# Three experts computed for all tokens in token order, five from dispatched rows

## The edit

Experts 5 and 6 are worked out for all 2048 tokens in token order, in eight chunks of 512 tokens (`whole_unit`, `whole_down`), while GpSimd writes the rows; expert 7 is worked out in the same way after the five dispatched experts 0 to 4. The input of these three is the normalised rows themselves, turned once by TensorE and split. Their output is added to `x1` right from PSUM, with a gate that is zero for each token that did not choose the expert. There are five windows in place of eight, the rows of the three experts are not written, and `late` is gone.

```diff
...
+    GAP = 2
+    NE = E - GAP - 1
+    WHOLE = [NE + w for w in range(GAP + 1)]
...
+    def weights_of(p):
+        return WHOLE[p] if p < GAP else WHOLE[GAP] if p == NE + GAP else p - GAP
...
+            for p in range(2, 4):
+                sp.wait_ge(S["w_first_ok"], p - 1)
+                load_in(p)
...
+            for w in range(GAP):
+                sp.wait_ge(S["whole_out"], G * (w + 1))
+                load_out(2 + w)
+            for e in range(2, NE + 1):
+                if e < NE:
+                    read_window(e, e % 2)
+                p = e + GAP
+                if p > 3:
+                    sp.wait_ge(S["w_in_ok"], p - 3)
+                    load_in(p)
                 sp.wait_ge(S["outB_done"], e - 1)
-                sp.dma_start(wout_w[:, h], W_out[e].rearrange("(c p) h -> p c h", p=P))\
-                    .then_inc(S[f"ld_wout{h}"], 16)
+                load_out(p)
...
+            def first_weights(p):
+                pool.wait_ge(S["w_first_hi"], p + 1)
+                pool.tensor_tensor(w_in_lo[:, p, :], win_w[:, p, :], w_in_hi[:, p, :], ALU.subtract)\
+                    .then_inc(S["w_first_ok"], 1)
...
+                if s in (4, 5):
+                    first_weights(s - 4)
...
-            for g in range(2, G):
-                rows(g)
+            def weights_hi(p):
+                h = p % 2
+                act.wait_ge(S[f"ld_win{h}"], 16 * (p // 2 + 1))
+                nc.scalar.activation(w_in_hi[:, h, :], win_w[:, h, :], ACT.Copy).then_inc(S["w_in_hi_ok"], 1)
+            def x_hi(g):
+                act.wait_ge(S["xT_done"], g + 1)
+                nc.scalar.activation(state_hi[:, g * GB:(g + 1) * GB, :].rearrange("p b k -> p (b k)"),
+                                     bank[4 + g][:], ACT.Copy).then_inc(S["xT_hi_ok"], 1)
+            def whole_gelu(u):
+                act.wait_ge(S["whole_unit"], u + 1)
+                if u > 1:
+                    act.wait_ge(S["whole_hid"], u - 1)
+                nc.scalar.activation(act_a[:, u % 2, :], whole_ps(u, 0)[:], ACT.Gelu).then_inc(S["whole_gelu"], 1)
+            x_hi(0)
+            x_hi(1)
+            rows(2)
+            whole_gelu(0)
+            whole_gelu(1)
+            x_hi(2)
+            whole_gelu(2)
+            rows(3)
+            whole_gelu(3)
             route_exp()
+            whole_gelu(4)
+            x_hi(3)
+            for u in range(5, FC * G * GAP):
+                whole_gelu(u)
+                if u == FC * G + 2:
+                    weights_hi(2)
...
+            def turn_rows(g):
+                pe.wait_ge(S["rows_ok"], (g + 1) * GB)
+                pe.wait_ge(S[("r_done", "z_done", "hn_out", "narg_ready")[g]], NS)
+                if g == G - 1:
+                    pe.wait_ge(S["rank_out"], G)
+                    pe.wait_ge(S["inside_ok"], 1)
+                for j in range(GB):
+                    last = nc.tensor.transpose(bank[4 + g][:, j * P:(j + 1) * P], rows_sb[:, g * GB + j, 0:D],
+                                               ident[:])
+                last.then_inc(S["xT_done"], 1)
+            def whole_unit(u):
+                w, c, f = u // (FC * G), u // FC % G, u % FC
+                h = w % 2 if w < GAP else (NE + GAP) % 2
+                pe.wait_ge(S["xT_ok"], c + 1)
+                if w < GAP:
+                    pe.wait_ge(S["w_first_ok"], w + 1)
+                else:
+                    pe.wait_ge(S["w_in_ok"], NE + GAP - 1)
+                if u == 0:
+                    pe.wait_ge(S["upd_hi_ok"], NS)
+                elif u == 1:
+                    pe.wait_ge(S["rank_out"], G - 1)
+                    pe.wait_ge(S["logit_ok"], G)
+                    pe.wait_ge(S["x1_ready"], G)
+                elif w == GAP and u % (FC * G) < 2:
+                    pe.wait_ge(S["hid_done"], NE * UNITS)
+                else:
+                    pe.wait_ge(S["whole_hid"], u - 1)
+                for k in range(2):
+                    cut = slice(k * F + f * P, k * F + (f + 1) * P)
+                    hi, lo = (t[:, c * GB:(c + 1) * GB, :].rearrange("p b k -> p (b k)") for t in (state_hi, state_lo))
+                    last = product(whole_ps(u, k)[:], w_in_hi[:, h, cut], w_in_lo[:, h, cut], hi, lo, True, True)
+                last.then_inc(S["whole_unit"], 1)
+            def whole_down(n):
+                w, c = n // G, n % G
+                h = w % 2 if w < GAP else (NE + GAP) % 2
+                pe.wait_ge(S[f"ld_wout{h}"], 16 if w < GAP else 16 * ((NE + GAP) // 2 + 1))
+                pe.wait_ge(S["whole_hid"], FC * (n + 1))
+                if w == GAP:
+                    pe.wait_ge(S["winT_ok"], NE)
+                    pe.wait_ge(S["y_ready"], 2 * NE)
+                elif w:
+                    pe.wait_ge(S["whole_sum"], n - G + 1)
+                for j in range(GB):
+                    for f in range(FC):
+                        last = nc.tensor.matmul(bank[4 + c][:, j * D:(j + 1) * D],
+                                                hid[:, n % 2, f, j * P:(j + 1) * P], wout_w[:, h, f, :],
+                                                start=(f == 0), stop=(f == FC - 1))
+                last.then_inc(S["whole_out"], 1)
+            turn_rows(0)
+            turn_rows(1)
             ranks(2)
             logits(3)
             turn_state(s)
+            whole_unit(0)
+            whole_unit(1)
             ranks(3)
             pe.wait_ge(S["before_ok"], G + 1)
             nc.tensor.matmul(bank[7][:, 0:E], ones_b[:], before[:, G, 0:E], start=True, stop=True)\
                 .then_inc(S["cnt_done"], 1)
+            turn_rows(2)
+            whole_unit(2)
+            whole_down(0)
+            whole_unit(3)
+            whole_unit(4)
+            whole_down(1)
+            turn_rows(3)
+            whole_unit(5)
+            whole_unit(6)
+            whole_down(2)
+            whole_unit(7)
+            for n in range(G, G * GAP):
+                whole_unit(FC * n)
+                whole_down(n - 1)
+                whole_unit(FC * n + 1)
+            whole_down(G * GAP - 1)
...
+                    pe.wait_ge(S["whole_sum"], G * GAP)
...
+            whole_unit(FC * G * GAP)
+            whole_unit(FC * G * GAP + 1)
+            for n in range(G * GAP + 1, G * (GAP + 1)):
+                whole_unit(FC * n)
+                whole_down(n - 1)
+                whole_unit(FC * n + 1)
+            whole_down(G * (GAP + 1) - 1)
...
+            def weights_lo(p):
+                h = p % 2
+                dve.wait_ge(S["w_in_hi_ok"], p - 1)
+                nc.vector.tensor_tensor(w_in_lo[:, h, :], win_w[:, h, :], w_in_hi[:, h, :], ALU.subtract)\
+                    .then_inc(S["w_in_ok"], 1)
+            def x_lo(g):
+                dve.wait_ge(S["xT_hi_ok"], g + 1)
+                hi, lo = (t[:, g * GB:(g + 1) * GB, :].rearrange("p b k -> p (b k)") for t in (state_hi, state_lo))
+                nc.vector.tensor_tensor(lo, bank[4 + g][:], hi, ALU.subtract).then_inc(S["xT_ok"], 1)
+            def whole_hid(u):
+                n, f = u // FC, u % FC
+                dve.wait_ge(S["whole_gelu"], u + 1)
+                if 2 <= n < G * GAP or n >= G * GAP + 2:
+                    dve.wait_ge(S["whole_out"], n - 1)
+                elif n >= G * GAP:
+                    dve.wait_ge(S["outB_done"], NE)
+                nc.vector.tensor_tensor(hid[:, n % 2, f, 0:GN], act_a[:, u % 2, :], whole_ps(u, 1)[:], ALU.mult)\
+                    .then_inc(S["whole_hid"], 1)
+            def whole_add(n, done):
+                w, c = n // G, n % G
+                dve.wait_ge(S["whole_out"], n + 1)
+                if w:
+                    dve.wait_ge(S["whole_sum"], n - G + 1)
+                for j in range(GB):
+                    b = c * GB + j
+                    last = nc.vector.scalar_tensor_tensor(x1[:, b, :], bank[4 + c][:, j * D:(j + 1) * D],
+                                                          gate_whole[:, w, b:b + 1], x1[:, b, :], ALU.mult, ALU.add)
+                last.then_inc(done, 1)
+            x_lo(0)
             take_logits(3)
             residual(3)
             moments(3)
             pick(3)
+            x_lo(1)
             count(3)
+            whole_hid(0)
+            whole_hid(1)
+            x_lo(2)
+            whole_hid(2)
             shift(3)
             route(3)
             counts()
             gate_args()
+            whole_hid(3)
+            whole_hid(4)
+            x_lo(3)
             gates()
+            for u in range(5, FC * G):
+                whole_hid(u)
+            dve.wait_ge(S["gate_ok"], 1)
+            dve.wait_ge(S["rows_ok"], B)
+            for n in range(G, G * GAP):
+                whole_add(n - G, S["whole_sum"])
+                whole_hid(FC * n)
+                whole_hid(FC * n + 1)
+                if n == G + 1:
+                    weights_lo(2)
+            for n in range(G * (GAP - 1), G * GAP):
+                whole_add(n, S["whole_sum"])
...
```

(140 more changed lines are left out.)

36 lines of the change are left out of this document (10 added, 26 removed).

## The computation

```python
def rmsnorm_attention_gru(slots, P):            # three iterations of
    q_proj = rmsnorm(slots) @ Wq.T
    attn = softmax(q_proj @ k_proj.T * SCALE, axis=-2)
    attn = attn / (attn.sum(-1) + EPS)
    slots = gru_cell(attn @ v_proj, slots)
x = x + tanh(g_xattn) * slots                   # slots start as layernorm(x)
xf = layernorm(x)                               # 2048 rows of 128
top_vals, top_idx = top_k(softmax(xf @ Wg), 2)  # 8 experts
keep = place_in_expert < 640
gates = top_vals * keep / sum(top_vals * keep)
a, g = split(inp[e] @ W_in[e], 2)               # inp[e]: the 640 rows of expert e
out_e = (gelu(a) * g) @ W_out[e]                # 128 -> 2 * 256, 256 -> 128
x = x + tanh(g_ffn) * sum over k of gates[k] * out of the k-th expert
```

## The kernel as it stood

| what | us |
|---|---|
| median of three runs (lowest, highest) | 251.22 (248.43, 252.07) |
| the profiled execution's own time | 248.72 |
| its span | 247.0 |
| TensorE busy (matmuls) | 170.6 |
| VectorE busy | 167.1 |
| GpSimd busy | 148.9 |
| ScalarE busy | 116.9 |
| a share's DMA issue on GpSimd (x35), mean | 1.01 |
| a row write's DMA issue on GpSimd (x32), mean | 1.03 |
| gating product of 384 columns on VectorE, mean | 0.55 |
| Gelu of 384 columns on ScalarE, mean | 0.49 |

### One profiled run, no edit

How to read it: one execution, slowest core, us unless ns; L and a number is a source line. 1 busy time by engine, 2 the same in 40 slices (tenths; PEclk the granted TensorE clock), 3 DMA queues, 4 the chain that set the end, 5 groups by cost and what they waited for, 6 DMA issues and landing times.

```text
span 247.0 us, 3807 instructions
## 1 busy us (share of the span) xinstructions
PE 170.6 (69%) x1082; PEld 147.0 (60%) x1082; DVE 167.1 (68%) x547; ACT 116.9 (47%) x355; POOL 148.9 (60%) x151
## 2 busy tenths in 40 slices
PE   2775889999989899897962400005999999995000
PEld 1464778988778788673631300004999999994000
DVE  2889839999999999997889648001544444551595
ACT  3266066778867697636461212003556655542000
POOL 5564995276657766682678887720068777777400
PEclk9999799999999999997999555555799999999655
DMA  6999600000000000000101111122234455411965
GB/s 183 222 387 401 257 0 0 3 1 1 3 1 0 0 3 0 1 3 1 44 33 56 44 44 55 55 58 76 67 102 140 161 159 162 158 38 52 338 198 170
DMA packets 20502, 22.69 MB, mean 92 GB/s; under 512 B 2601, under 2 KB 15237, under 8 KB 20481
## 3 DMA queue, kind: packets, MB, share of 16 engines
q1 hardware_dynamic: 13941, 16.07, 20.3%
q0 software_dynamic: 2304, 4.27, 5.2%
q10 hardware_dynamic: 4236, 2.10, 3.0%
HBM read 11.27 MB, written 11.68 MB: 93 GB/s over the span
## 4 chain that ended last, share of the span: by engine, by line
PE 47%; DVE 21%; ACT 8%; issue 8%; POOL 7%; DMA 6%; SPq 0%; DVEq 0%; POOLq 0%
PE bank L809 8%; PE bank L811 7%; PE bank L810 7%; PE bank L982 7%; DVE x L1448 5%; POOL windows L471 5%; PE bank L760 4%; DVE rhn L1129 3%; ACT probs L554 3%; ACT rows_sb L616 2%; PE bank L952 2%; PE bank L795 2%; PE bank L804 2%; PE bank L774 2%; DMA x_tok<-in_x_dram 2%
## 5 line engine op out<-in xcount | busy, mean ns | idle before, releaser
L493 POOL DMA_INDIRECT shares<-y,idx x35 | 35.4, 1011 | 28.1 <-ACT y L687 19.6
L471 POOL DMA_INDIRECT windows<-rows_sb,dest x32 | 33.1, 1033 | 13.7 <-issue 8.2
L1431 DVE TENSOR_TENSOR hid<-act_a,bank 128x384 f32<-128x384 f32 (+1 forms) x32 | 15.5, 485 | 27.8 <-ACT act_a L676 27.8
L809 PE MATMUL bank<-winT_hi,w_in_hi 128*128 128x384 f32 (+1 forms) x64 | 22.6, 354 | 2.1 <-DVE winT_lo L1415 1.9
L952 PE MATMUL bank<-ident,win 128*128 128x128 f32 x40 | 6.6, 304 | 23.5 <-DMA win<-windows 23.5
L554 ACT ACTIVATE probs<-bank,nmax,rstd_c 77x128 f32<-77x128 f32 x48 | 21.2, 449 | 2.1 <-DVE nmax L1097 2.1
L811 PE MATMUL bank<-winT_hi,w_in_lo 128*128 128x384 f32 (+1 forms) x64 | 20.5, 320 | 0.0
L810 PE MATMUL bank<-winT_lo,w_in_hi 128*128 128x384 f32 (+1 forms) x64 | 20.5, 320 | 0.0
L676 ACT ACTIVATE act_a<-bank 128x384 f32<-128x384 f32 (+1 forms) x32 | 14.0, 438 | 13.2 <-PE bank L811 12.6
L982 PE MATMUL bank<-wout_w,hid 128*128 128x128 f32 x160 | 20.0, 279 | 0.0
L952 PEld LDWEIGHTS bank<-ident,win 128*128 128x128 f32 x40 | 5.6, 160 | 23.9 <-DMA win<-windows 23.6
(11 more groups left out here) (184 smaller groups left out, 529.4 us busy)
## 6 DMA issues: line engine op xcount, KB each, us to landing
windows<-blank SPq DMA_DIRECT2D x8, 330.0 KB, 6.6
win<-windows SPq DMA_DIRECT2D x8, 330.0 KB, 2.9
win_w<-in_L_ffn_W_in_dram SPq DMA_DIRECT2D x8, 256.0 KB, 3.4
shares<-zeros SPq DMA_DIRECT2D x4, 512.0 KB, 6.0
share_in<-shares SPq DMA_DIRECT2D x4, 512.0 KB, 5.4
x_tok<-in_x_dram ACTq DMA_DIRECT2D x4, 256.0 KB, 4.8
wout_w<-in_L_ffn_W_out_dram SPq DMA_DIRECT2D x8, 128.0 KB, 2.6
late<-zeros SPq DMA_DIRECT2D x4, 256.0 KB, 5.7
```

The costliest lines, as they stand in the source:

```text
L471: pool.indirect_dma_start(windows, bass.IndirectOffsetOnAxis(dest[:, b, k:k + 1], 0), rows_sb[:, b, :], None, bounds_check=E * WIN - 1, oo ...
L493: pool.indirect_dma_start(rows_to, bass.IndirectOffsetOnAxis(idx[:, e % 2, c:c + 1], 0), y[:, e % 2, c, :], None, bounds_check=last_row, o ...
L809: nc.tensor.matmul(out, w_hi, x_hi, start=start, stop=False)
```

## Forecast, written ahead of the run

It took GpSimd's row writes to bound the kernel where the change acts, then TensorE, and VectorE's adding at the end. Terms +15 - 19.7 + 16 - 8 were given as near +4 us: 255 us predicted, range 247 to 263.

## Timing with the edit

New time over old: 1.043, so slower.

The changed kernel takes 265.48 us (median of four, 261.41 to 269.70) against 251.19 us (248.43 to 252.07). In a second set it took 267.16 us (266.43 to 269.79) against 250.15 us, a ratio of 1.069 (1.060 to 1.079). Its executions fall into two groups some 5 us apart, and the first set's ratio, 1.043 with an interval of 1.030 to 1.057, is worked out from its two short ones, 261.41 and 261.77 us, of which there is no trace.

What follows compares the result with a forecast made beforehand.

Steps and rivals of the forecast that it cites:

- slower: Outcome for the whole kernel: slower by over 2%, chance 0.40.
- same: Outcome for the whole kernel: time within 2% of the kernel before, chance 0.40.
- last state's turn to first dispatched unit: Stage holding two whole experts: first dispatched unit starts near 188 us; stage ends 15 us later after 2 us clock credit.
- three dispatched experts less: Dispatched stage on TensorE: three experts leave at 6.56 us per dispatched expert, -19.7 us.
- whole expert at the end: After the dispatched experts: one whole expert of four chunks is added, +16 us.
- tail: After the last product: falls from 21 to 13 us (-8), with 48 closing adds becoming about 36.
- price of a chunk: 512 tokens on TensorE: units of 1.3 us and eight output products of 0.93 us, about 3.6 us per chunk.
- would just fit if it ran unbroken: Row-write stretch: two experts' 29 us, startable at 140 us, against idle time that ended at 171 us.
- the shares land under the last expert: End of kernel: shares land during the last whole expert, one reason given for the tail's -8 us.
- gate chain: Row-write stretch: gate chain of 4.1 us and activation-table changes hold VectorE's products, +5.5 us.
- 3 + 2.5 + 5.5 + 2.5 + 4 + 2.7: Before the first dispatched unit: half-clock units, routing matmuls and transposes, gate chain with table changes, hand-offs, chunk sums, first window.
- The credit of 2 us: First dispatched unit: it ran at half clock before; no longer doing so was worth 2 us.

## Review

### Why the direction was right and the size too small

**The main cause.** The second expert worked out for all tokens during the row writes has no idle time left to go into. An expert for all 2048 tokens takes TensorE four chunks of 512 tokens at 4.87 us each, 19.5 us; a dispatched one takes 6.56 us. The way from the last state's turn to the first dispatched unit had 30.95 us in the kernel before, and the first whole expert takes all of that with its waits (34.90 us where it is the only one). With one whole expert there instead of two (and six dispatched instead of five) the kernel took 254.73 us where the changed one took 267.16 and the kernel before 250.15: 12.4 of the 17 us come from this one expert; the shortest executions of the two differ by 12.1 us (249.27 against 261.41). In the traces that way became 18.8 us shorter, 34.90 against 53.68, and the added dispatched expert cost 7.0.

**The sum, term by term.** The prediction was 255 us in a range of 247 to 263, with +4 us as its sum; it gave "slower" and "same" 0.40 each. The medians, 265.48 and 267.16 us, lie above that range, the two shortest executions, 261.41 and 261.77 us, within it. Spans of the two traces, of 265.4 and 247.0 us:

| term | predicted us | measured us | from |
|---|---|---|---|
| ahead of the change | 0 | +4.1 | 144.10 - 139.96 |
| last state's turn to first dispatched unit | +15 (17, less 2 for a full clock behind it) | +22.7 | 53.68 - 30.95 |
| three dispatched experts less | -19.7 | -19.9 | 34.82 - 54.71 |
| whole expert at the end | +16 | +21.0 | 253.62 - 232.60 |
| tail | -8 | -9.6 | 11.78 - 21.38 |
| sum | +3.3 (given as near +4) | +18.4 | 265.4 - 247.0 |

**The step that failed.** It is the price of a chunk, which is 512 tokens of one expert: "eight output products take 0.93 us", and so a chunk 3.6 us and two experts 29 us that "would just fit if it ran unbroken". The row of the kernel before showed twenty instructions in 2.33 us, and the prediction took them for twenty products. They are ten: an expert's 640 rows make five blocks, with two products each (so five pairs, and not the ten pairs of the description of the kernel before), and each of these f32 products stands in the trace as two instructions. A chunk's eight products are sixteen instructions and took 2.02 us, so a chunk took 4.87 us (its two units 2.8 us in place of 2.6) and two experts 39 us, more than the 31 us of the stretch even with nothing in the way. Counting the products in the program against the count in the row would have shown it. The Trainium skill says on the page FP8 and Floating Point Precision, under TensorE Precision Notes, that true FP32 takes four passes through the array. The trace agrees in size: an f32 product of 128 columns took 2.02 / 8 = 0.25 us, and a product of four times the columns in float32r, the format of the split parts, 0.23.

The same mistake is in the end term: 16 us were forecast, 21.0 measured. Two terms were sized well: three dispatched experts (-19.7 forecast, -19.9 measured) and the tail (-8 and -9.6), since the shares land under the last expert, as the prediction said.

**The waits were sized too high, and one credit was wrong.** On top of two experts' products the prediction put 20 us of half clock, routing, gate chain, hand-offs, closing sums and the first window (3 + 2.5 + 5.5 + 2.5 + 4 + 2.7); from 140 us that adds up to 189 us, given as near 188. The 53.68 us from the last state's turn to the first dispatched unit hold 39.0 us of chunks, so 14.7 us are left for all of that. Products 10 us too small and waits 5.5 us too large partly cancel, so it is partly luck that the forecast came as near as it did. The gate chain (the arithmetic on VectorE that makes the gates) cost 3.3 us of waiting and 1.5 us of half clock behind it, near the 5.5 forecast; with the gate arithmetic and the exponential moved behind the fourth chunk TensorE waited 2.6 us, and the way to the first dispatched unit was 1.2 us shorter. Each of the two table changes for the exponential took 1.28 us, and they ran while TensorE had queued units. The Trainium skill (ScalarE: Activation LUTs, What ACT_TABLE_LOAD costs) gives about 1283 ns for the load, which agrees, and about 1380 ns of drain on top for every switch, which this trace does not show: the next activation starts 0.01 us after each load. The credit of 2 us for a first dispatched unit at full clock did not come: in the 5.08 us of closing sums and window turn TensorE was busy for 1.05 us, its mean granted clock there was 0.74, and the unit ran at 0.32 us for 384 columns, as before the change.

**The other candidates.** The whole expert at the end is nearly neutral: with that expert dispatched instead the kernel took 264.96 us against 267.16. Its 21.0 us on TensorE replace 7.5 us of a dispatched expert and 11.7 us of tail (23.44 against 11.78), in which the last row results are written and read back. Even with one whole expert during the row writes the kernel only comes near the time before, with 254.73 us against 250.15 (shortest executions 249.27 and 248.43). So the idle time that the change went after was real, but it is worth only a dispatched expert of 6.56 us, and the way to the first dispatched unit took 4 us more than before (34.90 against 30.95). A kernel with no whole expert during the row writes and one at the end was not run.

**What stays open.** 4.1 of the 18.4 us arose ahead of the change, in steps whose order of work hardly changed. Of these, 1.4 us stand already at the update products of the third step from the end (105.19 against 103.83 us). In this trace the six update products of the last step took 5.49 us, at half clock, and in the kernel before 2.84; there the step before had paid with 4.48 against 2.84 here. The rest was not followed. The two shortest executions, near 261.5 us, have no trace, so where they are shorter is not shown. Whether the change makes such a loss ahead of it likelier, by its earlier weight splits or by its shorter list of transfers at the start, was not tested.

### What to carry to other kernels

Before idle time is filled, the whole price of the filler on the engine that does it belongs beside the idle time of that engine, and against it what the filler removes elsewhere: here 19.5 us of products to save 6.6. The first piece has the idle time to itself and the second pays in full, so they are to be priced one by one. A row's count is a count of instructions: it is to be divided by the products that the program issues there before a price per product is taken from it.

### What the runs showed of the hardware

TensorE's granted clock fell after a stretch in which it had little to do, and the place of the half-clock time differs between executions of one program. In the changed kernel's second trace TensorE was busy for 1.41 of the 4 us from 122 to 126, and then the granted clock was 0.50 over six products on the path:

```profile
122.00:126.00 4.00, 1.41 (x13) 0.80 (x11) 3.72 (x30) 0.22 (x1) 2.72 (x3) 1.00 0.06 19
126.00:128.00 2.00, 0.94 (x5) 0.45 (x5) 1.89 (x10) 0.69 (x2) 1.39 (x3) 0.72 0.06 20
128.00:133.40 5.40, 5.40 (x8) 2.31 (x8) 2.34 (x4) 3.39 (x7) 4.49 (x4) 0.50 0.09 30
```

In the same program's first trace the six products of the step before ran long too, 4.54 us against 2.84 (the first line of each pair; second trace, then first):

```profile
115.58 2.84 PE L887 MATMUL bank<-upd_all,wih_all 128*128 128x512 f32 x6 [0.69 <-ACT upd_all L599]
127.96 5.49 PE L887 MATMUL bank<-upd_all,wih_all 128*128 128x512 f32 x6 [0.69 <-ACT upd_all L599]
...
117.86 4.54 PE L887 MATMUL bank<-upd_all,wih_all 128*128 128x512 f32 x6 [0.69 <-ACT upd_all L599]
130.37 5.49 PE L887 MATMUL bank<-upd_all,wih_all 128*128 128x512 f32 x6 [0.69 <-ACT upd_all L599]
```

In the kernel with the gate arithmetic moved, which stands behind these steps, the last step's products ran at full clock (2.84 us) and those of the step before at half (4.46 us). The Trainium skill (TensorE: Matmul & The Clock Gate, What's actually happening) says of the ramp to full clock at the start of a kernel that it is run-variable, and puts its penalty below 1% of a typical kernel. The traces agree that half-clock time varies from run to run; but here it falls in the middle of the kernel, and executions of one program lay between 261.41 and 269.70 us, 3% apart, of which the clock's share was not separated.

Not every slow product stands at a low granted clock. In the changed kernel's second trace eight score products at 13.54 us took 1.97 us where the kernel before took 1.09 at 13.02 us, and the granted clock is 1.00 there in both. Why stays open.
